# Conv attention, global attention and a mixture of experts on one core: longer lags, wider variances, more products of ones, a later clearing

**Profiler page.** How to read it: one execution, slowest core, us unless ns; L and a number is a source line. 1 busy time by engine, 2 the same in 40 slices (tenths; PEclk the granted TensorE clock), 3 DMA queues, 4 the chain that set the end, 5 groups by cost and what they waited for, 6 DMA issues and landing times.

```text
span 426.1 us, 5584 instructions
## 1 busy us (share of the span) xinstructions
PE 404.1 (95%) x1880; PEld 308.5 (72%) x1885; DVE 313.1 (73%) x701; ACT 297.8 (70%) x577; POOL 96.8 (23%) x94
## 2 busy tenths in 40 slices
PE   7989779999999999999999899999999999997995
PEld 3678678658877888888887688888888776644872
DVE  3488855467887898889889978988899265647744
ACT  1357674437969899999997989999998301446980
POOL 8100003122042062202210215643620000224015
PEclk9599998889999999999999999999999999979998
DMA  7980000000000000000000073000000000000002
GB/s 277 377 274 3 2 2 0 0 2 1 0 2 1 2 1 1 2 1 0 2 0 2 1 268 130 0 0 2 1 0 2 0 2 0 0 2 1 1 2 98
DMA packets 5262, 15.51 MB, mean 36 GB/s; under 512 B 690, under 2 KB 1906, under 8 KB 4978
## 3 DMA queue, kind: packets, MB, share of 16 engines
q1 hardware_dynamic: 4802, 14.19, 9.2%
q10 hardware_dynamic: 432, 0.97, 0.6%
HBM read 14.08 MB, written 1.08 MB: 36 GB/s over the span
## 4 chain that ended last, share of the span: by engine, by line
PE 79%; DVE 10%; ACT 7%; issue 3%; POOLq 0%; POOL 0%; DVEq 0%; ACTq 0%
PE ps L1045 12%; PE ps L1047 12%; PE ps L1046 12%; PE ps L1029 11%; PE ps L1137 7%; PE ps L981 3%; DVE nmax_all L1486 3%; PE ps L807 3%; PE ps L975 2%; PE ps L952 2%; PE ps L930 2%; PE ps L905 1%; PE ps L966 1%; PE ps L851 1%; ACT exps L688 1%
## 5 line engine op out<-in xcount | busy, mean ns | idle before, releaser
L1486 DVE TENSOR_REDUCE nmax_all<-ps 128x1 f32<-128x1024 f32 x128 | 156.6, 1223 | 8.3 <-PE ps L1047 6.6
L688 ACT ACTIVATE exps<-ps,nmax_all 128x1024 bf16<-128x1024 f32 x128 | 143.3, 1132 | 18.0 <-DVE diag_all L1491 17.4
L1045 PE MATMUL ps<-qT_hi,kT_hi 128*128 128x512 f32 x256 | 104.8, 409 | 2.8 <-ACT exps L688 1.3
L1047 PE MATMUL ps<-qT_hi,kT_lo 128*128 128x512 f32 x256 | 99.8, 390 | 0.0
L1046 PE MATMUL ps<-qT_lo,kT_hi 128*128 128x512 f32 x256 | 99.7, 390 | 0.0
L473 POOL TENSOR_TENSOR qT_lo<-xq,qT_hi 128x1024 fp32r<-128x1024 f32 x16 | 38.3, 2392 | 169.9 <-ACT xq L678 169.9
L1045 PEld LDWEIGHTS ps<-qT_hi,kT_hi 128*128 128x128 f32 x256 | 48.1, 188 | 16.5 <-ACT exps L688 2.8
L1029 PE MATMUL ps<-xn,wqkv 128*128 128x342 f32 (+3 forms) x256 | 59.3, 385 | 0.0
L1046 PEld LDWEIGHTS ps<-qT_lo,kT_hi 128*128 128x128 f32 x256 | 48.1, 188 | 10.8 <-issue 0.2
L1047 PEld LDWEIGHTS ps<-qT_hi,kT_lo 128*128 128x128 f32 x256 | 48.1, 188 | 10.3
L1029 PEld LDWEIGHTS ps<-xn,wqkv 128*128 128x128 f32 x256 | 43.8, 194 | 12.1 <-issue 1.6
(11 more groups left out here) (214 smaller groups left out, 571.1 us busy)
## 6 DMA issues: line engine op xcount, KB each, us to landing
xs_first<-a_store SPq DMA_DIRECT2D x4, 512.0 KB, 5.6
xs_second<-a_store SPq DMA_DIRECT2D x4, 512.0 KB, 8.7
wqkv<-laid_qkv_weights SPq DMA_DIRECT2D x1, 1536.0 KB, 6.1
wvT<-laid_qkv_weights_T SPq DMA_DIRECT2D x1, 1536.0 KB, 9.5
xq<-laid_x_queries SPq DMA_DIRECT2D x2, 512.0 KB, 6.3
xk<-laid_x_keys SPq DMA_DIRECT2D x2, 512.0 KB, 7.7
x<-in_x SPq DMA_DIRECT2D x1, 1024.0 KB, 12.4
w<-in_L_ffn_W SPq DMA_DIRECT2D x1, 1024.0 KB
```

The lines of the kernel that those rows point to most:

```text
L688: a.activation(exps[:, n % 2, :], slot(job_slot(("score", u, n))), ACT.Exp, bias=nmax_all[:, col:col + 1], accum_out=sum_all[:, col:col + ...
L1045: mm(tgt, keys_hi, qT_hi[:, u % 2, at], start=True, stop=False)
L1047: last = mm(tgt, keys_lo, qT_hi[:, u % 2, at], start=False, stop=True)
L1486: v.tensor_reduce(nmax_all[:, col:col + 1], slot(place), AX_X, ALU.max, negate=True)\
```

**Starting point.**

| What | Value |
| --- | --- |
| median of three runs | 427.84 us |
| the profiled execution, its span | 427.82 us, 426.1 us |
| TensorE, VectorE, ScalarE, GpSimd busy | 404.1, 313.1, 297.8, 96.8 us |
| mean granted TensorE clock | 0.964 of full |

**Task.**

```python
# 1. group norm, then attention of each pixel over its 7 x 7 neighbours, then batch norm and relu
frac = einsum('bchw,bcphw->bhwp', q, unfold(k)); frac = where(frac != 0, frac, -inf)
out  = einsum('bhwp,bcphw->bchw', softmax(frac), unfold(v))
x = x + relu(batch_norm(out) * gamma + beta)
# 2. layer norm over 128 channels of 1024 tokens, then attention with 8 heads of width 128
score = einsum('bnqh,btqh->bnth', q, k) * d ** -0.5
attn  = softmax(score, axis=1)
av    = einsum('bnnh,bnqh->bnqh', attn, v)      # only the diagonal of attn is used
t = t + av.reshape(b, n, d * h) @ W0 + b0
# 3. layer norm, routing of each image to 2 of 8 experts by its mean token, gelu FFN, layer norm
t = t + layer_norm(out + x) * gamma + beta
```

**Change tried.** The first attention's transposes go from two to three steps behind the scores, and its value products from three to four, which makes the loop one step longer; in the last steps two products of ones stand ahead of the value products. The clearing of conv_e on GpSimd waits for the three scaled convolution weights of image 0. Variances are made with 64 equal columns in place of one (the root reads every 64th). The products with the bias vectors move from ahead of the folds to between them. Products of ones are added at the start (3, behind the root of group norm), and in the second and third layer norms.

```diff
--- before.py
+++ after.py
@@ -294,13 +294,14 @@
 
         LN_PARTS = [((0, 1), (2, 3)), ((0, 1), (2, 3)), ((0, 1), (2,), (3,))]
 
+        WIDE = 64
         ident_of_tiles = ident[:, :].rearrange("p (i n) -> p i n", i=1).broadcast_to([P, 4, P])
 
         def rstd_of(c):
             return rstd[:, 4 * c:4 * c + 4].rearrange("p (i n) -> p i n", n=1).broadcast_to([P, 4, P])
 
         CONV_TILES = N // P
-        LAG_T, LAG_V = 2, 3
+        LAG_T, LAG_V = 3, 4
         CONV_STEPS = CONV_TILES + LAG_V
         CHUNKS = HW // 512
 
@@ -441,6 +442,7 @@
 
 
             g.memset(probs[:, :, BAND:KEYS], 0.0).then_inc(zeroed, 1)
+            pool.wait_ge(ws_ready[0], 3)
             g.memset(conv_e[:, :, :], 0.0).then_inc(zeroed, 1)
 
             pool.wait_ge(conv_w_in, 16)
@@ -643,7 +645,8 @@
 
                 act.wait_ge(LN[k]["var"], n + 1)
                 tiles = slice(4 * LN_PARTS[k][n][0], 4 * LN_PARTS[k][n][-1] + 4)
-                a.activation(rstd[:, tiles], bank(var_bank, 0, 4 * len(LN_PARTS[k][n])), ACT.Sqrt, bias=norm_eps[:, :])\
+                a.activation(rstd[:, tiles], bank(var_bank, 0, 4 * len(LN_PARTS[k][n]) * WIDE)[:, ::WIDE],
+                             ACT.Sqrt, bias=norm_eps[:, :])\
                     .then_inc(LN[k]["sqrt"], 1)
 
             square(0, 0)
@@ -836,6 +839,8 @@
             keep_warm(7, 1)
             group_variance(0)
             keep_warm(7, 2)
+            pe.wait_ge(gn_root, 1)
+            keep_warm(7, 3)
             pe.wait_ge(conv_w_in, 16)
 
             def project_job(kind, c):
@@ -906,6 +911,9 @@
                                           keys[:, b, key:key + hi - lo], start=False,
                                           stop=queries is conv_q_lo, skip_group_check=True)
                     last.then_inc(cs_ps, 1)
+                if s == CONV_TILES:
+                    for job in (("q", 2 * CHUNKS - 1), ("v", 2 * CHUNKS - 1)):
+                        taken(*job)
                 n = conv_at(s, LAG_T)
                 if n is not None:
                     if n >= 3:
@@ -925,6 +933,8 @@
                 if n is not None:
                     b, i = n // PER_IMAGE, n % PER_IMAGE
                     taken("v", CHUNKS * b + min((i + 2) // 4, CHUNKS - 1))
+                    if s > CONV_TILES:
+                        keep_warm(7, 2)
                     pe.wait_ge(ct_sb, n + 1)
                     for k in range(3):
                         last = mm(bank(out_bank(n), KEYS, 512), vtok[:, b, (i + k) % BLOCKS, :],
@@ -939,10 +949,9 @@
             pe.wait_ge(w0_in, 16)
             pe.wait_ge(cols_in, 16)
             pe.wait_ge(cm_sb, CONV_TILES)
-            for h in range(HEADS):
-                last = mm(bank(VB_BANK, 3 * h, 3 * h + 3), w0[:, h, :], bqkv[:, :, h], start=True, stop=True)
-            last.then_inc(vb_ps, 1)
-            mm(bank(VB_BANK, 3 * HEADS, 3 * HEADS + E), mean_w[:, :], b2_all, start=True, stop=True).then_inc(b2_ps, 1)
+
+            def vector_products(h):
+                return mm(bank(VB_BANK, 3 * h, 3 * h + 3), w0[:, h, :], bqkv[:, :, h], start=True, stop=True)
 
             def fold_products(n):
 
@@ -954,10 +963,16 @@
                 last.then_inc(f_m_ps, 1)
 
             pe.wait_ge(wvT_in, 16)
-            for job in (("q", 2 * CHUNKS - 1), ("v", 2 * CHUNKS - 1)):
-                taken(*job)
             for n in range(FOLD_BANKS):
                 fold_products(n)
+                if n == 0:
+                    mm(bank(VB_BANK, 3 * HEADS, 3 * HEADS + E), mean_w[:, :], b2_all, start=True, stop=True)\
+                        .then_inc(b2_ps, 1)
+                if n < 4:
+                    vector_products(2 * n)
+                    last = vector_products(2 * n + 1)
+                if n == 3:
+                    last.then_inc(vb_ps, 1)
             for signal, count, times in ((bn_root, 1, 3), (bn_aff, 1, 3), (bn_relu, 1, 3), (bn_relu, 2, 2)):
                 pe.wait_ge(signal, count)
                 keep_warm(5, times)
@@ -971,8 +986,9 @@
                 chunks = LN_PARTS[k][part]
                 pe.wait_ge(LN[k]["square"], c + 1)
                 for i in range(4 * c, 4 * c + 4):
-                    at = i - 4 * chunks[0]
-                    last = mm(bank(n, at, at + 1), squares[:, i * P:(i + 1) * P], mean_w[:, 0:1], start=True, stop=True)
+                    at = (i - 4 * chunks[0]) * WIDE
+                    last = mm(bank(n, at, at + WIDE), squares[:, i * P:(i + 1) * P], mean_w[:, 0:WIDE],
+                              start=True, stop=True)
                 if c == chunks[-1]:
                     last.then_inc(LN[k]["var"], 1)
 
@@ -1169,6 +1185,7 @@
             pe.wait_ge(t1_ready, 6)
             channel_means(1, 2, t1, "mean", 4)
             channel_means(1, 3, t1, "mean", 5)
+            keep_warm(2, 5)
             variances(1, 1, 0, 2)
             variances(1, 1, 0, 3)
 
@@ -1181,7 +1198,7 @@
             def logit_biases(b):
                 return mm(bank(2, b * E, (b + 1) * E), ones[0:1, :], br[:, :], start=False, stop=True)
 
-            keep_warm(2, 2)
+            keep_warm(2, 3)
             pe.wait_ge(ffn_in, 64)
             logits(0)
             logits(1)
@@ -1190,7 +1207,7 @@
             spread(1, 2, 1)
             pe.wait_ge(LN[1]["diagonal"], 4)
             spread(1, 3, 3)
-            keep_warm(0, 4)
+            keep_warm(0, 6)
             logits(2)
             logits(3)
             logit_biases(1).then_inc(lg_ps, 1)
@@ -1244,8 +1261,9 @@
                 if n in (4, 6):
                     variances(2, 0, 6, n // 2 - 2)
             variances(2, 1, 7, 2)
+            keep_warm(3, 4)
+            variances(2, 2, 0, 3)
             keep_warm(3, 3)
-            variances(2, 2, 0, 3)
             for c in range(3):
                 pe.wait_ge(LN[2]["diagonal"], c + 1)
                 spread(2, c, 1 + c)
```

**Forecast.** The prediction took TensorE, busy for 95% of the span, to bound the kernel. Start 3, first attention 0, folds 2 and normalisations 3.5 summed to 8.5 us saved, so about 419.5 us, range 415.5 to 425 us eight times in ten.

**Effect.** The edit saved 3.0% of the run time.

The changed kernel takes 413.29 us (median of four runs, 412.74 to 416.40) against 427.35 us for the kernel before beside it. The ratio is 0.9703, with a 95% interval of 0.9630 to 0.9776: faster by about 3%. The forecast of 419.5 us had the direction and undervalued the gain; the time lies under its range of 415.5 to 425 us.

What follows compares the result with a forecast made beforehand.

Steps and rivals of the forecast that it cites:

- the first attention: First attention: longer lag removes perhaps 1 us, the longer drain costs about 0.8 us; counted as zero.
- the three layer norms: Normalisations: if 64-column products and filler hold the clock, each stage returns up to 1.9 us; counted 3.5 us for all three.
- The start: Start: scalings ready about 1.3 us earlier, three projections of 1.92 us take about half; counted 3 us.
- the statistics of the second image: Start: image 1's statistics, beside the later clearing, give back part of the gain; no separate size stated in the prediction.
- The drain: End of first attention: one step longer, with ScalarE's table load inside it, costing about 0.8 us.
- Folds and batch norm: Folds of 7.07 us, mostly at half clock: vector products no longer ahead and more filler before them; counted 2 us.
- The prices of the spreads: Normalisations: pairs of four-tile spreads take 1.72 us at full clock, but 3.62 and 3.71 us after two variance stages.
- the discount for doubtful clocks: Normalisations: VectorE and doubtful clocks cut the up to 1.9 us per stage, leaving 3.5 us for all three.
- The feared losses: Slower case: clock falls anyway, filler delays ready work, later clearing holds up VectorE, drain costs its step; about 430 us; slower: 0.05.

**Why the direction was right and the gain too small.**

**The main cause.** TensorE's granted clock no longer falls to half (1.2 GHz) at the seams between stages. In the profile of the kernel before five stretches run at half clock, and the mean over the span is 0.964; with the change it is 0.998. The kernel before shows the price by itself, from run to run: 426.91 us at a mean clock of 0.964, 421.08 us at 0.986; a line through its 13 runs beside the experiments gives 2.8 us for 0.01. Their mean clock is 0.975, that of the changed kernel's four runs is 0.996; by that line the clock is worth about 6 of the 11 us between 424.47 us, the median of the 13, and 413.29 us (an estimate, carried beyond 0.986). The other 5 us are there at equal clock: the late clearing gives 1.2 to 1.9 us (runs with and without it alone, compared at 0.972, 0.976, 0.980 and 0.986), the long lags 1.5 to 1.6 us (at 0.998, 414.83 us with the short ones), and the rest lies in part in the chain to the batch norm; it was not measured by itself.

Two terms of the forecast failed: the first attention, counted as nothing, gave 2.6 us, and the three layer norms, counted as 3.5 us, gave 5.8 in the traces. The start was undersized by 1.7 us.

**The start: counted 3 us, 4.7 in the traces.** The mechanism was right. Beside GpSimd's clearing of 2.23 us two of VectorE's scalings are recorded with 1.57 and 1.70 us (they overlap: all three took 1.96 us), against 0.28 us without it; TensorE paused for 1.93 us, and behind that pause three projections ran at half clock. The Trainium skill has a rule for this on the page "SBUF — State Buffer", section "SBUF: two separate sides": the port pair that VectorE (in some of its operations) and GpSimd share is an exclusive lock for a whole instruction, and the loser blocks; the trace agrees, the scalings were released as the clearing ended. What was off is the deduction. The earlier scalings (1.3 us) and three projections at half their time (2.9 us) come to 4.2 us; the forecast took about 1.2 us off for the statistics of the second image, and that loss did not come (two statistics instructions beside the clearing take 1.28 us, alone 1.27). The first projection came 1.5 us earlier, and the work from there to the first scores took 4.37 us instead of 7.54. With the clearing put back early the kernel took 416.8 us; with the late clearing alone in the kernel before, 421.38 us instead of 424.47.

**First attention: counted zero, 2.6 us in the traces.** This step failed. It was argued from the stretch of 30 to 50 us, where TensorE is busy for 19.5 of 20 us, that a longer lag could remove little. The idle time lay outside that stretch: from 49.39 to 63.30 us TensorE was busy for only 9.70 of 13.91 us. With no projections left between the steps a tile's transposes waited for its normalisation on VectorE, the longest time (1.96 us) behind statistics of the first image for the batch norm, which stood before it in VectorE's program; another 1.55 us went behind ScalarE's table load. Rows of the kernel before (a window, the statistics in the chain of waits, and TensorE's wait):

```profile
49.39:56.56 7.17, 5.21 (x45) 4.92 (x43) 6.23 (x19) 4.05 (x11) 0.00 (x0) 1.00 0.01 2
...
50.60 0.68 DVE bn L1335
...
52.95 0.52 PE L921 MATMUL ps<-ident,probs 128*128 128x128 f32 x3 [1.96 <-DVE probs L1372]
```

The drain was priced in the right direction: from the start of the last scores to the end of the last value product 7.5 us before, 9.5 after. But the last scores came 36.4 us after the first before and 31.9 us after them with the change, which is more than the drain costs. With the lags put back alone the stretch took 43.3 us instead of 41.3, at full clock both times: 2.0 of the 2.6 us are the lag's.

**Folds and batch norm: counted 2 us, 1.6 in the traces.** The size was about right. ScalarE's root of the batch variance came 4.0 us after the statistics before and 1.0 after. VectorE then waited 1.53 us for the products with the bias vectors, which had moved behind the folds, and TensorE's own row of products set the rest. The 48 fold products, 7.07 us before, take 5.78 us at full clock. They kept it with the short lags too, and were partly at half clock again with the late clearing alone (0.72 on average from 60 to 66 us), so by these profiles, one of each, the clock there hangs on the moved products or on the products of ones in the drain; no run separates these two.

**The three layer norms: counted 3.5 us, 5.8 in the traces** (first with its projections 2.95, second 2.33, last 0.50). The prices of the spreads were right, 3.62 and 3.71 us became 1.77 and 1.98. The step that failed was the discount for doubtful clocks, and also the reason given, that wide variances and products of ones would hold the clock. In the second and the last layer norm no run shows that they do: without the added products of ones the kernel took 413.62 us, with one-column variances both stages kept full clock, and in the profile with only the late clearing, where neither edit is in, both kept it too and took 12.38 and 10.35 us, against 12.62 and 10.28 with the whole change. So the gain of these two stages is that the half clock of one long execution of the kernel before is gone, and not shown to be the work of the edits made there; what kept the clock up stays open. The wide variances may matter in the first layer norm: with one column the kernel took 416.09 us, and in its profile the second group of variances and the spread took 3.3 us more. They do not ensure it, since with the short lags the clock fell there behind wide variances too. Their cost was judged rightly: 16 products take 1.89 us with 64 columns and 1.84 with one. In the last layer norm the spreads gained 1.8 us of 5.25, but 0.65 us of new products of ones stand in front of them and the work behind them took 5.08 us instead of 4.47; the stage gained 0.5.

**The feared losses.** No loss from filler in front of ready work is clear of the scatter (413.09 us without that of the start, 413.62 without that of two layer norms; that of the drain was not taken out by itself), the clearing at its new place held up nothing that the trace shows, and the drain's loss was repaid in the loop.

The Trainium skill, page "TensorE: Matmul & The Clock Gate", section "What's actually happening", says that the lowered clock is the default and activity releases it. The trace agrees: the clock fell behind pauses of TensorE, as behind the 1.93 us at the start, and it came back under dense work. Not every pause brought a fall: none followed the 1.96 us in the first attention of the kernel before. The same program gives different mean clocks from run to run, 0.964 to 0.986 before.

**What to carry to other kernels.**

Where the clock row of a profile shows half clock at the seams, look for the pause ahead of each fall and for what caused it: here a clearing on another engine, which nobody waited for until much later, held a small VectorE operation on the path. Read idle time stage by stage up to the ends of a loop, not from its densest part. List the mean clock beside the time of every run: two kernels are compared at equal clock first, and what remains is a matter of how often the clock falls. A stage that looks cured in one pair of profiles may only have been unlucky in the first: look whether it is also cured in a run without the edit.

**What was not expected of the hardware.**

- The same program lands on several mean clocks: 13 runs of the kernel before lay at 0.964 to 0.986, 426.91 to 421.08 us. Falls are not tied to a place in the program: behind nearly the same pause in the first attention (1.96 and 1.95 us) the clock stayed full in the profile of before and fell in that with the late clearing alone, where the second and last layer norms kept full clock without any edit to them. With one profile of each, that the moved clearing did this, and not the scatter from run to run, is not shown.
- A product of 128 x 128 with 64 columns of 32-bit data costs as much as one with a single column: 16 took 1.89 us against 1.84, with fifteen weight loads of 1.75 us in both.
- A VectorE scaling of 128 x 128 takes 0.28 us alone and is recorded with up to 2.49 us beside one GpSimd clearing of 2.23 us.
